# A gated cross-attention block in float32 halves: the FFN's low-rank weights side by side in one matmul of 272 columns

## The chip, the cores and the metric

The kernel runs on one core of a Trainium2 chip. The metric is the device time of one execution in microseconds (us), lower is better. The kernel before has a median of 825.57 us over 3 runs (824.78 to 827.47). The engines are called PE (TensorE), VectorE (DVE in rows), ScalarE (ACT), GpSimd (POOL) and SP, whose queue issues the transfers. PEld is PE's loading of weights.

## What is computed

Cut to what matters here; B = 8 sequences of 128 tokens, D = 512 features.

```python
# cross attention with 32 heads of 128, added to x through a tanh gate
x = x + tanh(g_xattn[0]) * xattn(layernorm(x), ctx_4096, ...)
# the FFN: a base linear layer, and a low-rank part of 8 experts of rank 16, two of them per token
xf = layernorm(x)
probs = softmax(xf @ W_router.T)                  # [1024, 8]
topk_probs, topk_idx = top_k(probs, 2)
topk_probs = topk_probs / sum(topk_probs)
combine = einsum('nk,nke->ne', topk_probs, one_hot(topk_idx))
h = einsum('nd,erd->ner', xf, A)                  # [1024, 8 * 16]
hw = h * combine[:, :, None]
out = xf @ W_base.T + b_base + einsum('ner,eor->no', hw, B) * 2
x = x + tanh(g_ffn[0]) * out
```

## The kernel before

Every engine has its own program, written out by hand, and the programs meet at semaphores alone (`wait_ge`, `then_inc`). An engine runs its program strictly in order, so the order of calls at the end of each engine's part is the schedule. Nothing in it is planned by a tool at build time.

Large products are taken in float32 precision by splitting each operand into a high part (the value copied to fp32r by ScalarE, names in `_hi`) and a low part (the rest, subtracted by VectorE, names in `_lo`). `three_passes` (L323) adds hi x hi, hi x lo and lo x hi into one PSUM bank. Each of the matmuls loads its stationary operand anew.

The part that the change touches is the end of the program. Up to there PE has projected queries, keys and values and run attention by a Strassen-like scheme of seven products (M1 to M7). What remains:

- **The output projection.** 56 units `output(n)` of 12 matmuls of 512 columns. Unit n reads `t_hl` and `s_hl` of slot n mod 4. SP loads `t_raw` and `s_raw`, ScalarE makes the high parts (`o_hi(n)`, L861) when output(n - 4) has freed the slot, and VectorE makes the low parts (`o_lo(n)`, L1179). `o_sum(i)` (VectorE, L1221) and `o_copy(i)` (ScalarE) bring finished products from PSUM to `ct`. The last, o_sum(5) and o_copy(6), come after output(47) and output(55).
- **Back to tokens.** `out_transposes(t)` (PE, L1561) turns batch t of `ct` round. `add_output(t)` (VectorE, L1231) adds it to x in `acc` and takes mean and variance (`mv`). For each pair of batches GpSimd computes 1/std (`rstd1`, L707), then `center(t)` (VectorE, L1238) writes the normalised `xn`, and GpSimd adds the bias `bb` to `acc` (`add_bias`, L713). `x1_transposes(t)` (PE, L1576) turns `xn` round, `tokens1_hi(t)` (ScalarE, L923) and `tokens1_lo(t)` (VectorE, L1245) split it into `x1_hi` and `x1_lo`. In the rows the latter two are called x_hi and x_lo.
- **The low-rank part,** in pairs g of batches 2g and 2g + 1. `lora(g)` (PE, L1585) multiplies both batches by the 136 columns of `lora_hi` and `lora_lo`: 128 of A, 8 of the router. Both batches of a pair share one PSUM bank (2 or 4). `routing(g)` (VectorE, L1261) is a chain of 19 small steps with one exponential on ScalarE in it (`router_exp`, L927), ended by the product `hw`. `hw_transposes(g)` (PE, L1605) writes it transposed into the same bank, `hwt_hi` and `hwt_lo` (ScalarE L931, VectorE L1293) split it.
- **The base part and the end.** `base(t)` (PE, L1599) is 12 matmuls of 512 columns, and `up(g)` (PE, L1611) adds three per batch from `hwt`. `finish(t)` (VectorE, L1297) adds the result to `acc`, SP stores it. The last batch is finished and stored in two halves.

The weights of the FFN are split on the way, `ffn_hi` and `ffn_lo` behind the units n of `LORA_AT`, `BASE_AT` and `UP_AT`, two later. All waits of one call stand in front of its first instruction, and whatever the engine has behind it waits too.

Of the kernel before, what the change touches and what calls it, by code (L numbers as in the profile page):

```python
# [6 lines left out]
F32R = mybir.dt.float32r  # L7
# [3 lines left out]
ALU = mybir.AluOpType  # L11
# [3 lines left out]
P = 128  # L15
# [64 lines left out]
ROUTE_SHIFTED = 3  # L80
ROUTE_STEPS = 19
# [4 lines left out]
def flamingo_block(nc, x, ctx_t, mask, gates, bias, ln_w, w_qk, w_v, w_o, w_base, w_lora, w_up, b_base, out):  # L86
# [4 lines left out]
    with stack:  # L91
# [69 lines left out]
        with third:  # L161
# [21 lines left out]
            lora_hi = sb("lora_hi", [P, DC, LW], F32R, on=third)  # L183
            lora_lo = sb("lora_lo", [P, DC, LW], F32R, on=third)
# [27 lines left out]
        ps_lora = [bank[n] for n in (2, 4, 2, 4)]  # L212
# [45 lines left out]
        lora_ps, route, lexp_ok, hw_ok = [sem(n) for n in ("lora_ps", "route", "lexp_ok", "hw_ok")]  # L258
# [465 lines left out]
        def _(act):  # L724
# [223 lines left out]
            def ffn_hi(n):  # L948
# [6 lines left out]
                if n - 2 == LORA_AT:  # L955
                    act.wait_ge(lora_in, 16)
                    act.activation(lora_hi[:, :, :], raw_lora[:, :, :], ACT.Copy).then_inc(ffn_hi_ok, 1)
# [9 lines left out]
            for n in range(FIRST_SPLIT, 51):  # L967
# [4 lines left out]
            tokens1_hi(0)  # L972
            o_hi(51)
            tokens1_hi(1)
            o_hi(52)
            o_hi(53)
            o_hi(54)
            tokens1_hi(2)
            o_hi(55)
            tokens1_hi(3)  # L980
            router_exp(0)
            hwt_hi(0)
            o_copy(NP - 1)
            router_exp(1)
# [3 lines left out]
            router_exp(2)  # L988
            tokens1_hi(6)
            tokens1_hi(7)  # L990
            hwt_hi(2)
            router_exp(3)
# [3 lines left out]
        def _(ve):  # L996
# [264 lines left out]
            def routing(g):  # L1261
                ve.wait_ge(lora_ps, g + 1)
                lora = ps_lora[g][:, 0:2 * LW].rearrange("p (b n) -> p b n", b=2)
                link(ve.tensor_copy(lg[:, :, :], lora[:, :, ER:LW]))
                link(ve.tensor_reduce(lmax[:, :], lg[:, :, :], AX.X, ALU.max))
                link(ve.tensor_tensor(lg[:, :, :], lg[:, :, :], spread(lmax[:, :], E), ALU.subtract))
                assert steps[0] == ROUTE_STEPS * g + ROUTE_SHIFTED
                ve.wait_ge(lexp_ok, g + 1)
# [18 lines left out]
                if g:  # L1287
# [3 lines left out]
                                 lora[:, :, 0:ER].rearrange("p b (e r) -> p b e r", e=E), weight, ALU.mult).then_inc(hw_ok, 1)  # L1291

            def hwt_lo(g):  # L1293
                ve.wait_ge(hwt_hi_ok, g + 1)
                lo(hwt[:, :, 1, :], ps_lora[g][:, 0:2 * P].rearrange("p (b n) -> p b n", b=2), hwt[:, :, 0, :]).then_inc(hwt_lo_ok, 1)
# [8 lines left out]
            def ffn_lo(n):  # L1304
# [15 lines left out]
            for n in range(FIRST_SPLIT, 45):  # L1320
# [6 lines left out]
            add_output(0)  # L1327
            add_output(1)
# [384 lines left out]
```

## Time and profile before

| | |
|---|---|
| median of 3 runs | 825.57 us (824.78 to 827.47) |
| the profiled execution | 826.02 us |
| its span, first to last instruction | 824.1 us |
| TensorE busy | 814.4 us (99%) |
| VectorE busy | 635.2 us (77%) |
| ScalarE busy | 495.7 us (60%) |
| GpSimd busy | 289.1 us (35%) |

The profile is of one execution. Times in its rows are us from the start of the span. Of the time of the execution, 1.9 us lie outside its span. Matmuls are pipelined and their ends are modelled, so their durations overlap and sum to more than the time they take. Busy time of an engine says nothing of whether it is waited for: that is seen from the chain of waits that ended last, and from what stood idle before a row.

### The profile page before, as it was taken

To read this page: it belongs to the slowest core of one execution; us is meant where nothing else is said; L and a number is where in the kernel's file an instruction comes from. 1 tells how busy PE (TensorE), PEld (TensorE's weight loads), DVE (VectorE), ACT (ScalarE), POOL (GpSimd) and SP (SyncE) were. 2 spreads that over 40 slices of the span, in tenths; PEclk is the share of its full clock that TensorE was granted. 3 is DMA by queue.
4 is the path that set the end of the run, shared out by engine and by line. 5 is a ranking of instruction groups with operands and counts; after the bars stand their busy time and mean duration, and the time that the engine had idled before them with its cause. 6 is when DMAs were issued, how large, how long until landed. Compare 5 with 4: busy or idle time off the path is not lost.

```text
span 824.1 us, 13080 instructions
## 1 busy us (share of the span) xinstructions
PE 814.4 (99%) x4318; PEld 692.9 (84%) x4318; DVE 635.2 (77%) x985; ACT 495.7 (60%) x1156; POOL 289.1 (35%) x309
## 2 busy tenths in 40 slices
PE   8999999999999999999999999999999899999998
PEld 7787887888888888888888888888888788887886
DVE  5976477557888888788888877987878677789676
ACT  4546655447666766666676666666677577666201
POOL 0213230002455365564654653644534300003230
PEclk9999999999999999999999999999999999999999
DMA  8465355688546664565566555645788899988002
GB/s 321 144 197 171 117 167 169 213 248 266 168 144 186 193 206 144 184 224 163 171 204 186 162 184 194 201 142 179 219 299 307 317 390 398 339 299 261 1 27 77
DMA packets 132594, 168.52 MB, mean 204 GB/s; under 512 B 9392, under 2 KB 84016, under 8 KB 132272
## 3 DMA queue, kind: packets, MB, share of 16 engines
q1 hardware_dynamic: 132528, 167.70, 62.3%
q8 instruction: 35, 0.57, 0.3%
q14 instruction: 31, 0.25, 0.1%
HBM read 111.04 MB, written 62.91 MB: 211 GB/s over the span
## 4 chain that ended last, share of the span: by engine, by line
PE 86%; DVE 6%; DMA 2%; ACT 2%; issue 2%; POOL 1%; SPq 0%; DVEq 0%; ACTq 0%; POOLq 0%
PE bank L327 69%; PE bank L1492 7%; PE bank L1509 6%; PE bank L1500 3%; DVE t_hl L998 1%; DMA raw_v<-in_w_v 1%; DVE s_hl L998 1%; DMA t_spill<-x_at 1%; DVE wv L998 1%; DVE stats L1002 1%; ACT t_hl L868 1%; ACT pr L857 0%; PE bank L1435 0%; POOL x_at L663 0%; PE bank L1579 0%
## 5 line engine op out<-in xcount | busy, mean ns | idle before, releaser
L327 PE MATMUL bank<-cb,wq 128*128 128x512 f32 x672 | 177.2, 399 | 0.0
L327 PE MATMUL bank<-xb,wq 128*128 128x512 f32 x672 | 177.2, 399 | 0.0
L327 PE MATMUL bank<-t_hl,s_hl 128*128 128x512 f32 x672 | 157.4, 392 | 2.6 <-DVE s_hl L998 2.6
L327 PE MATMUL bank<-wv,cb 128*128 128x512 f32 x672 | 154.6, 390 | 1.8 <-DVE wv L998 1.4
L327 PEld LDWEIGHTS bank<-wv,cb 128*128 128x128 f32 x672 | 125.5, 188 | 29.7 <-DVE wv L998 3.1
L327 PEld LDWEIGHTS bank<-t_hl,s_hl 128*128 128x128 f32 x672 | 124.8, 188 | 28.5 <-DVE s_hl L998 3.2
L652 POOL TENSOR_TENSOR bm<-bias_sb,mneg 128x512 f32<-128x512 f32 x64 | 75.1, 1173 | 202.8 <-DVE pr L1164 166.9
L327 PEld LDWEIGHTS bank<-cb,wq 128*128 128x128 f32 x672 | 121.8, 188 | 22.9
L327 PEld LDWEIGHTS bank<-xb,wq 128*128 128x128 f32 x672 | 121.7, 188 | 22.9
L857 ACT ACTIVATE pr<-pr,nmax 128x128 f32<-128x128 f32 x256 | 99.2, 394 | 8.8 <-DVE nmax L1166 8.8
L998 DVE TENSOR_TENSOR t_hl<-t_raw,t_hl 128x1024 fp32r<-128x1024 f32 x56 | 71.2, 1272 | 27.0 <-ACT t_hl L868 26.8
L868 ACT ACTIVATE t_hl<-t_raw 128x1024 fp32r<-128x1024 f32 x56 | 59.3, 1058 | 41.3 <-PE bank L327 29.9
L998 DVE TENSOR_TENSOR wq<-sq,wq 128x512 fp32r<-128x512 f32 x64 | 68.6, 1081 | 10.0 <-ACT wq L794 10.0
L1509 PEld LDWEIGHTS bank<-pt_sb,v_sb 128*128 128x128 f32 x512 | 66.9, 191 | 5.0
L998 DVE TENSOR_TENSOR wq<-raw,wq 128x512 fp32r<-128x512 f32 x48 | 38.5, 804 | 42.1 <-ACT wq L794 42.0
L1492 PE MATMUL bank<-k_sb,q_sb 128*128 128x128 f32 x512 | 67.6, 275 | 0.0
L1509 PE MATMUL bank<-pt_sb,v_sb 128*128 128x128 f32 x512 | 67.3, 274 | 0.0
L1492 PEld LDWEIGHTS bank<-k_sb,q_sb 128*128 128x128 f32 x512 | 62.5, 192 | 0.2
L794 ACT ACTIVATE wq<-sq 128x512 fp32r<-128x512 f32 x64 | 40.0, 627 | 26.0 <-PE bank L327 26.0
L1164 DVE TENSOR_TENSOR pr<-bank,bm 128x512 f32<-128x512 f32 x64 | 43.9, 686 | 10.1 <-PE bank L1492 10.1
L857 ACT ACTIVATION_READ_ACCUMULATOR pr<-pr,nmax 128x1 f32 x256 | 49.4, 193 | 0.0
L1177 DVE TENSOR_TENSOR pr<-pr,rinv 128x512 f32<-128x512 f32 x64 | 45.8, 716 | 2.2
(158 smaller groups left out, 1176.5 us busy)
## 6 DMA issues: line engine op xcount, KB each, us to landing
t_raw<-t_spill SPq DMA_DIRECT2D x56, 512.0 KB, 5.9
v_spill<-stage SPq DMA_DIRECT2D x64, 256.0 KB, 3.1
raw<-in_w_qk SPq DMA_DIRECT2D x32, 512.0 KB, 5.7
v_sb<-v_spill SPq DMA_DIRECT2D x64, 256.0 KB, 3.1
s_raw<-s_spill SPq DMA_DIRECT2D x56, 256.0 KB, 6.0
t_spill<-x_at SPq DMA_DIRECT2D x48, 256.0 KB, 3.3
s_piece<-in_w_o SPq DMA_DIRECT2D x64, 128.0 KB, 3.5
s_spill<-s_piece SPq DMA_DIRECT2D x32, 256.0 KB, 3.6
```

The source lines that it names most:

```text
L327: mm = pe.matmul(dst, a, b, start=first and n == 0, stop=last and n == total - 1, skip_group_check=True)
L652: pool.tensor_tensor(bm[:, :, :], head_bias, mneg[:, HALF * n:HALF * n + HALF, :], ALU.add).then_inc(bm_ok, 1)
L794: act.activation(wq[:, u % WRING, 0, :, :], wq_source(p, m), ACT.Copy).then_inc(wq_hi_ok, 1)
L857: last = act.activation(pr[:, s % 2, cols(k)], pr[:, s % 2, cols(k)], ACT.Exp, bias=nmax[:, k:k + 1], accum_out=sums[:, k:k + 1])
L868: act.activation(t_hl[n % ORING][:, 0, :, :], t_raw[n % ORING][:, :, :], ACT.Copy).then_inc(o_hi_ok, 1)
L998: return ve.tensor_tensor(dst, src, hi.bitcast(F32), ALU.subtract)
L1002: ve.bn_stats(stats[:, t, :], source(t)).then_inc(bn_sem, 1)
L1164: ve.tensor_tensor(pr[:, s % 2, :], ps_s[:, :], bm[:, :, :].rearrange("p b n -> p (b n)"), ALU.add).then_inc(scored, 1)
L1177: ve.tensor_tensor(own, own, rinv[:, :].unsqueeze(2).to_broadcast([P, HALF, P]), ALU.mult).then_inc(pr_ok, 1)
L1492: last = pe.matmul(ps_s[:, cols(k)], q_sb[:, j, cols(k)], k_sb[:, j, cols(k)], start=True, stop=True)
L1500: last = pe.transpose(ps_t[:, cols(k)], pr[:, s % 2, cols(k)], ident[:, :])
L1509: last = pe.matmul(ps_at[:, cols(k)], v_sb[:, s % VRING, k, :], pt_sb[:, cols(k)], start=True, stop=True)
```

## The change

The low-rank weights' two halves stand side by side in one tile `lora_hl` ([.., 2, 136]). Per batch and chunk of the features, the high part of the tokens is multiplied by both in one matmul of 272 columns, and the low part of the tokens by the high half in one of 136, which adds to the first half of the result. Each batch now has a PSUM bank of its own: banks 2 and 4 for pairs 0 to 2, banks 3 and 0 for pair 3. The second half of the result (x_hi times the low weights) is copied by ScalarE to a new tile `h_sum` (`low_part`), and VectorE adds it to the first half: the 8 router columns in front of the softmax, the 128 others while ScalarE computes the exponential. lora(1) and lora(2) wait until the bank pair has been read (hwt_lo_ok of the pair before), lora(3) for finish(3). `up` is called per batch. The programs of PE, VectorE and ScalarE are in another order from unit 41 on.

```diff
-            lora_hi = sb("lora_hi", [P, DC, LW], F32R, on=third)
-            lora_lo = sb("lora_lo", [P, DC, LW], F32R, on=third)
+            lora_hl = sb("lora_hl", [P, DC, 2, LW], F32R, on=third)
+            h_sum = sb("h_sum", [P, 2, 2, LW], on=third)
...
-        ps_lora = [bank[n] for n in (2, 4, 2, 4)]
+
+        ps_lora = [[bank[n] for n in pair] for pair in ((2, 4), (2, 4), (2, 4), (3, 0))]
...
+            def low_part(g):
+
+                act.wait_ge(lora_ps, g + 1)
+                if g >= 2:
+                    act.wait_ge(hw_ok, g - 1)
+                for k in range(2):
+                    act.activation(h_sum[:, g % 2, k, :], ps_lora[g][k][:, LW:2 * LW], ACT.Copy).then_inc(low_ok, 1)
...
             def routing(g):
                 ve.wait_ge(lora_ps, g + 1)
-                lora = ps_lora[g][:, 0:2 * LW].rearrange("p (b n) -> p b n", b=2)
-                link(ve.tensor_copy(lg[:, :, :], lora[:, :, ER:LW]))
+                ve.wait_ge(low_ok, 2 * g + 2)
+                low = h_sum[:, g % 2, :, :]
+                for k in range(2):
+                    link(ve.tensor_tensor(lg[:, k, :], ps_lora[g][k][:, ER:LW], low[:, k, ER:LW], ALU.add), wait=k == 1)
                 link(ve.tensor_reduce(lmax[:, :], lg[:, :, :], AX.X, ALU.max))
                 link(ve.tensor_tensor(lg[:, :, :], lg[:, :, :], spread(lmax[:, :], E), ALU.subtract))
                 assert steps[0] == ROUTE_STEPS * g + ROUTE_SHIFTED
+                for k in range(2):
+                    link(ve.tensor_tensor(low[:, k, 0:ER], ps_lora[g][k][:, 0:ER], low[:, k, 0:ER], ALU.add), wait=False)
                 ve.wait_ge(lexp_ok, g + 1)
...
                 ve.tensor_tensor(hw[:, :, :].rearrange("p b (e r) -> p b e r", e=E),
-                                 lora[:, :, 0:ER].rearrange("p b (e r) -> p b e r", e=E), weight, ALU.mult).then_inc(hw_ok, 1)
+                                 low[:, :, 0:ER].rearrange("p b (e r) -> p b e r", e=E), weight, ALU.mult).then_inc(hw_ok, 1)
...
             def lora(g):
                 pe.wait_ge(ffn_lo_ok, 1)
                 if g == 0:
                     pe.wait_ge(pt_ok, STEPS)
-                if g == 1:
                     pe.wait_ge(od_ok, 6)
-                if g >= 2:
-                    pe.wait_ge(hwt_lo_ok, g - 1)
+                elif g < 3:
+                    pe.wait_ge(hwt_lo_ok, g)
+                else:
+                    pe.wait_ge(y_ok, HALF)
                 for t in (2 * g, 2 * g + 1):
                     pe.wait_ge(x1t_lo_ok, t + 1)
-                    mm = three_passes(pe, ps_lora[g][:, LW * (t % 2):LW * (t % 2) + LW],
-                                      [(tok1, (lora_hi[:, c, :], lora_lo[:, c, :])) for c, tok1 in enumerate(tokens1(t))])
+                    own = ps_lora[g][t % 2]
+                    for c, (x_hi, x_lo) in enumerate(tokens1(t)):
+                        pe.matmul(own[:, 0:2 * LW], x_hi, lora_hl[:, c, :, :].rearrange("p w n -> p (w n)"), start=c == 0, stop=False,
+                                  skip_group_check=True)
+                        mm = pe.matmul(own[:, 0:LW], x_lo, lora_hl[:, c, 0, :], start=False, stop=c == DC - 1, skip_group_check=True)
                 mm.then_inc(lora_ps, 1)
```

PE's calls in the new order, from output(41) on:

```
out_transposes(0), output(41), output(42), out_transposes(1), out_transposes(2),
output(43), output(44), output(45), x1_transposes(0), output(46), output(47), x1_transposes(1),
output(48), out_transposes(3), output(49), lora(0), output(50), x1_transposes(2), output(51),
x1_transposes(3), output(52), hw_transposes(0), output(53), lora(1), output(54), output(55), base(0),
out_transposes(4), up(0), out_transposes(5), hw_transposes(1), base(1), up(1), out_transposes(6),
base(2), out_transposes(7), x1_transposes(4), up(2), x1_transposes(5), base(3), up(3),
x1_transposes(6), x1_transposes(7), lora(2), lora(3), base(4), base(5), hw_transposes(2), base(6),
base(7, (0, 1)), hw_transposes(3), up(4), up(5), base(7, (2, 3)), up(6), up(7)
```

The order of VectorE around o_sum(5) (the two instructions on `ct`), before; `t_hl` and `s_hl` are an o_lo, `xn` is a center, `x_lo` a tokens1_lo, `acc`, `stats`, `mv` an add_output:

```order
L1242 TENSOR_SCALAR xn<-acc,mv,scales 128x512
L998 TENSOR_TENSOR t_hl<-t_raw,t_hl 128x1024
L998 TENSOR_TENSOR s_hl<-s_raw,s_hl 128x512
L1229 TENSOR_TENSOR ct<-bank,ct 128x512 x2
L998 TENSOR_TENSOR t_hl<-t_raw,t_hl 128x1024
L998 TENSOR_TENSOR s_hl<-s_raw,s_hl 128x512
L1234 SCALAR_TENSOR_TENSOR acc<-bank,tg,acc 128x512
```

and now, from o_lo(49) on:

```order
L1012 TENSOR_TENSOR t_hl<-t_raw,t_hl 128x1024
L1012 TENSOR_TENSOR s_hl<-s_raw,s_hl 128x512
L1012 TENSOR_TENSOR x_lo<-bank,x_hi 128x512
L1256 TENSOR_SCALAR xn<-acc,mv,scales 128x512
L1012 TENSOR_TENSOR t_hl<-t_raw,t_hl 128x1024
L1012 TENSOR_TENSOR s_hl<-s_raw,s_hl 128x512
L1243 TENSOR_TENSOR ct<-bank,ct 128x512 x2
L1012 TENSOR_TENSOR t_hl<-t_raw,t_hl 128x1024
L1012 TENSOR_TENSOR s_hl<-s_raw,s_hl 128x512
L1012 TENSOR_TENSOR x_lo<-bank,x_hi 128x512
L1248 SCALAR_TENSOR_TENSOR acc<-bank,tg,acc 128x512
```

tokens1_lo(0) has come in front of center(1), o_lo(50) and o_sum(5), and tokens1_lo(1) in front of add_output(3).

VectorE in front of routing(0), before (its first instruction is the COPY):

```order
L1242 TENSOR_SCALAR xn<-acc,mv,scales 128x512
L998 TENSOR_TENSOR t_hl<-t_raw,t_hl 128x1024
L998 TENSOR_TENSOR s_hl<-s_raw,s_hl 128x512
L998 TENSOR_TENSOR x_lo<-bank,x_hi 128x512 x2
L998 TENSOR_TENSOR t_hl<-t_raw,t_hl 128x1024
L998 TENSOR_TENSOR s_hl<-s_raw,s_hl 128x512
L998 TENSOR_TENSOR x_lo<-bank,x_hi 128x512 x2
L1264 COPY lg<-bank 128x16
L1265 TENSOR_REDUCE lmax<-lg 128x2
```

and now:

```order
L1256 TENSOR_SCALAR xn<-acc,mv,scales 128x512
L1280 TENSOR_TENSOR lg<-bank,h_sum 128x8 x2
L1281 TENSOR_REDUCE lmax<-lg 128x2
L1282 TENSOR_TENSOR lg<-lg,lmax 128x16
L1285 TENSOR_TENSOR h_sum<-bank,h_sum 128x128 x2
L1287 TENSOR_REDUCE lsum<-lg 128x2
```

routing(0) follows center(3) at once; o_lo(54), o_lo(55), tokens1_lo(2) and tokens1_lo(3), which stood between them or before, come behind its end.

PE at the second half of lora(2), before, a matmul per kind, and then the same now:

```order
L327 MATMUL bank<-lora_hi,x_hi 128x136
L327 MATMUL bank<-lora_lo,x_hi 128x136
L327 MATMUL bank<-lora_hi,x_lo 128x136
L327 MATMUL bank<-lora_hi,x_hi 128x136
L327 MATMUL bank<-lora_lo,x_hi 128x136
L327 MATMUL bank<-lora_hi,x_lo 128x136
```

```order
L1618 MATMUL bank<-lora_hl,x_hi 128x272
L1620 MATMUL bank<-lora_hl,x_lo 128x136
L1618 MATMUL bank<-lora_hl,x_hi 128x272
L1620 MATMUL bank<-lora_hl,x_lo 128x136
```

Six matmuls for two chunks of the features have become four.

## Rows read from the trace of the kernel before

**Rows 1.** The page: TensorE's busy time, and the chain that ended last by engine.

```profile
PE 814.4 (99%) x4318; PEld 692.9 (84%) x4318; DVE 635.2 (77%) x985; ACT 495.7 (60%) x1156; POOL 289.1 (35%) x309
...
PE 86%; DVE 6%; DMA 2%; ACT 2%; issue 2%; POOL 1%; SPq 0%; DVEq 0%; ACTq 0%; POOLq 0%
```

**Rows 2.** Windows: busy time (instructions) of PE, PEld, DVE, ACT, POOL; clock, DMA.

```profile
756.00:770.00 14.00, 13.66 (x68) 10.70 (x67) 13.32 (x17) 7.29 (x10) 6.54 (x4) 1.00 0.27 89
770.00:820.00 50.00, 50.00 (x286) 43.10 (x285) 32.97 (x122) 5.78 (x14) 7.41 (x8) 1.00 0.09 32
```

**Rows 3.** Timeline of PE in lora(0): start, duration, instruction.

```profile
769.42 0.28 PE L327 MATMUL bank<-lora_lo,x_hi 128*128 128x136 f32 x1
...
771.88 0.28 PE L327 MATMUL bank<-lora_hi,x_lo 128*128 128x136 f32 x1
```

**Rows 4.** The chain that ended last, in order of time: start, time, what.

```profile
763.11 2.75 PE bank L327 x12
...
784.19 5.59 PE bank L327 x24
...
794.18 0.44 PE bank L1579 x4
```

**Rows 5.** The tile lora_hi: median durations (ns), first and last start.

```profile
L327 PE MATMUL bank<-lora_hi,x_hi x32: 226/275/310, 769.3 to 811.6; 128*128 128x136 f32 x32
...
L957 ACT ACTIVATE lora_hi<-raw_lora x1: 642/642/642, 717.3 to 717.3; 128x544 fp32r<-128x544 f32 x1
```

**Rows 6.** Timeline of DVE in routing(0): first step, behind the exponential, last.

```profile
772.59 0.16 DVE L1264 COPY lg<-bank 128x16 f32<-128x16 f32 x1
...
773.52 0.17 DVE L1269 TENSOR_REDUCE lsum<-lg 128x2 f32<-128x16 f32 x1 [0.36 <-ACT lg L929]
...
776.27 0.42 DVE L1290 TENSOR_TENSOR hw<-bank,comb 128x256 f32<-128x256 f32 x1
```

**Rows 7.** Timeline of ACT and DVE: hwt_hi(0) and hwt_lo(0).

```profile
777.94 0.38 ACT L935 ACTIVATE hwt<-bank 128x256 fp32r<-128x256 f32 x1 [4.53 <-PE bank L1608]
778.36 0.42 DVE L998 TENSOR_TENSOR hwt<-bank,hwt 128x256 fp32r<-128x256 f32 x1 [1.67 <-ACT hwt L935]
```

**Rows 8.** Timeline of DVE: o_lo(50), o_sum(5), add_output(3)'s end, center(2), (3), tokens1_lo(0), (1).

```profile
753.21 1.78 DVE L998 TENSOR_TENSOR s_hl<-s_raw,s_hl 128x512 fp32r<-128x512 f32 x1
754.91 1.27 DVE L1229 TENSOR_TENSOR ct<-bank,ct 128x512 f32<-128x512 f32 x2
...
759.35 0.18 DVE L1005 BATCH_NORM_AGGREGATE mv<-stats 128x2 f32<-128x6 f32 x1
...
761.85 0.55 DVE L1242 TENSOR_SCALAR xn<-acc,mv,scales 128x512 f32<-128x512 f32 x1 [0.61 <-POOL scales L711]
...
765.16 0.53 DVE L1242 TENSOR_SCALAR xn<-acc,mv,scales 128x512 f32<-128x512 f32 x1
...
768.46 1.27 DVE L998 TENSOR_TENSOR x_lo<-bank,x_hi 128x512 fp32r<-128x512 f32 x2
```

**Rows 9.** Timeline of PE: out_transposes(3), x1_transposes(2) and (3), the start of lora(0).

```profile
756.34 0.63 PE L1573 MATMUL bank<-ident,ct 128*128 128x128 f32 x4 [0.19 <-DVE ct L1229]
...
762.45 0.66 PE L1579 MATMUL bank<-ident,xn 128*128 128x128 f32 x4
...
765.75 0.66 PE L1579 MATMUL bank<-ident,xn 128*128 128x128 f32 x4
...
769.28 0.30 PE L327 MATMUL bank<-lora_hi,x_hi 128*128 128x136 f32 x1
```

**Rows 10.** Timeline at routing(2): GpSimd's two bias adds, and a step beside them.

```profile
801.33 2.78 POOL L716 TENSOR_TENSOR acc<-acc,bb 128x512 f32<-128x512 f32 x2 [0.66 <-DVE xn L1242]
...
802.02 0.86 DVE L1266 TENSOR_TENSOR lg<-lg,lmax 128x16 f32<-128x16 f32 x1
```

**Rows 11.** Timeline of PE: hw_transposes(0), and the last matmul.

```profile
777.52 0.38 PE L1608 MATMUL bank<-ident,hw 128*128 128x128 f32 x2
...
820.28 0.39 PE L327 MATMUL bank<-up_hi,hwt 128*128 128x512 f32 x1
```

More of the change, by code:

```diff
@@ L966, in _ @@
             act.wait_ge(gs_ok, 1)
-            for n in range(FIRST_SPLIT, 51):
+            for n in range(FIRST_SPLIT, 50):
                 o_hi(n)
@@ L972, in _ @@
             tokens1_hi(0)
+            o_hi(50)
             o_hi(51)
@@ L987, in _ @@
             tokens1_hi(5)
-            router_exp(2)
             tokens1_hi(6)
             tokens1_hi(7)
+            low_part(2)
+            router_exp(2)
+            low_part(3)
+            router_exp(3)
             hwt_hi(2)
-            router_exp(3)
             hwt_hi(3)
@@ L1319, in _ @@
             ve.wait_ge(consts_ok, E + 1)
-            for n in range(FIRST_SPLIT, 45):
+            for n in range(FIRST_SPLIT, 44):
                 o_lo(n)
@@ L1327, in _ @@
             add_output(0)
+            o_lo(44)
+            ffn_lo(44)
+            o_lo(45)
             add_output(1)
-            o_lo(45)
             o_lo(46)
             ffn_lo(46)
+            center(0)
+            o_lo(47)
             add_output(2)
-            o_lo(47)
             o_lo(48)
             ffn_lo(48)
-            center(0)
             o_lo(49)
+            tokens1_lo(0)
             center(1)
@@ L1341, in _ @@
             o_lo(51)
+            tokens1_lo(1)
             add_output(3)
@@ L1346, in _ @@
             center(3)
-            o_lo(54)
-            tokens1_lo(0)
-            tokens1_lo(1)
-            o_lo(55)
+            routing(0)
             tokens1_lo(2)
             tokens1_lo(3)
-            routing(0)
             hwt_lo(0)
+            o_lo(54)
+            o_lo(55)
             routing(1)
@@ L1359, in _ @@
             finish(1)
+            hwt_lo(1)
             center(4)
             center(5)
-            hwt_lo(1)
             add_output(6)
+            add_output(7)
+            finish(2)
             tokens1_lo(4)
-            tokens1_lo(5)
-            add_output(7)
             center(6)
             center(7)
-            routing(2)
-            finish(2)
+            tokens1_lo(5)
+            finish(3)
             tokens1_lo(6)
             tokens1_lo(7)
-            finish(3)
+            routing(2)
+            routing(3)
             hwt_lo(2)
-            routing(3)
             finish(4)
@@ L1630, in _ @@
             output(49)
+            lora(0)
             output(50)
@@ L1635, in _ @@
             output(52)
-            lora(0)
+            hw_transposes(0)
             output(53)
+            lora(1)
             output(54)
-            hw_transposes(0)
             output(55)
-            lora(1)
+            base(0)
             out_transposes(4)
+            up(0)
             out_transposes(5)
-            base(0)
+            hw_transposes(1)
             base(1)
-            hw_transposes(1)
-            up(0)
+            up(1)
+            out_transposes(6)
             base(2)
+            out_transposes(7)
             x1_transposes(4)
-            out_transposes(6)
+            up(2)
             x1_transposes(5)
-            out_transposes(7)
             base(3)
-            lora(2)
-            base(4)
-            up(1)
+            up(3)
             x1_transposes(6)
             x1_transposes(7)
+            lora(2)
+            lora(3)
+            base(4)
             base(5)
             hw_transposes(2)
-            lora(3)
             base(6)
-            up(2)
             base(7, (0, 1))
             hw_transposes(3)
+            up(4)
+            up(5)
             base(7, (2, 3))
-            up(3)
+            up(6)
+            up(7)
 def _layouts(x, ctx_4096, mask_BxSxS2_bk0, g_xattn, g_ffn, L0_xattn_position_bias, L0_xattn_ln_weight,
```

41 lines of the change are left out of this document (23 added, 18 removed).

## The prediction

> **What bounds the kernel now.** I read the page first: TensorE is busy for 814.4 of 824.1 us, and the chain that ended last is 86% TensorE [rows 1]. So the question is whether the PE instructions that go are on that chain, and whether anything starts to hold PE instead. The first edited line runs at 717.3 us [rows 5] and what PE executes differently begins behind it, so next come the windows from 756 us on [rows 2]. There PE is busy for 13.66 of 14 us and then for all of 50 us, and in the first of the two VectorE is at 13.32 of 14. The low-rank products lie on the path, and VectorE is nearly full ahead of them. As price of a matmul I take the distance between starts, because the modelled durations overlap. Of 136 columns: 22 starts in 2.46 us, 0.112 us each [rows 3]. Of 512 columns: 12 in 2.75 us in an output product (0.229), 24 in 5.59 us in a base product (0.233), mean 0.231; transposes of 128 columns: four in 0.44 us, 0.110 [rows 4]. 128 and 136 columns cost the same, so columns don't set that price; the weights loaded for each matmul are what they share.
>
> **Terms on PE.** Per batch the low-rank product has twelve matmuls of 136 columns, 96 in all: three kinds of 32 [rows 5]. It becomes four of 272 and four of 136. Two matmuls, each with its load of the same x_hi, turn into one: the gain is 32 x (2 x 0.112 - p). The trace has no p for 272 columns. From below it is 0.112, the price of 136. From above it is 0.224, two of them, and nothing is won. The straight line from 136 to 512 columns gives 0.112 + 136/376 x (0.231 - 0.112) = 0.155. I take the 512-column row, whose columns outlast the load as 272 do: at the granted clock of 1.00 [rows 2], 2.4 GHz, 512 columns are 0.213 us and 0.018 is added; 272 columns would be 0.113 + 0.018 = 0.131. Gain: 32 x 0.093 = 3.0 us, 0.74 per pair of batches; 3.6 at the lower end, 2.2 on the line, 0 at the upper end.
>
> The row of 136 columns says 0.112 us. The Trainium skill (TensorE: Matmul & The Clock Gate, section Back-to-back issue gap) gives an isolated matmul its columns over 2.4 GHz plus 2.5 ns: 0.059 us for 136, which this trace contradicts, and 0.116 for 272, by which the gain would be 3.5 us.
>
> **Terms off PE.** VectorE's copy of the logits becomes two small additions, and two of 128 columns are added while ScalarE computes the exponential, where VectorE idles for 0.36 us [rows 6]. The nearest rows, 16 columns and 256 columns, took 0.17 and 0.42 us [rows 6], so a pair takes 0.3 to 0.8; I add 0.1 for what hangs over. ScalarE gets eight copies of 136 columns, each at most the 0.38 us of 256 columns [rows 7]. It is busy 5.78 of 50 us there [rows 2]; the first pair runs while VectorE is still behind, the others before routing that PE asks for over 2 us later. The one tile for the weights changes no count. Splits that VectorE reaches up to 2 us later move their loads on SP's queue by as much, and PE reads the unit three outputs, 8.2 us, after its slot is free. I cost these at nothing; without that cover the 2 us would be PE's.
>
> **Waits, dated from the rows.** VectorE runs without a gap into o_sum(5) [rows 8], and the new order puts tokens1_lo(0) ahead of it: half of 1.27 us. o_sum(5) ends 0.64 late, and out_transposes(3), which began at 756.34, 0.16 behind it [rows 8, 9], now begins at 757.0. From there PE has 0.44, output(49) 2.75, lora(0) 8 x (0.131 + 0.112) = 1.95, then 2.75, 0.44, 2.75, 0.44, 2.75. It asks for hw_transposes(0) at 771.3.
>
> VectorE meanwhile: o_lo(51) and add_output(3) took from 756.18 to 759.53; with tokens1_lo(1), 0.64, and the 0.64 of before, add_output(3) ends at 760.8. From there to center(2) GpSimd's rstd1 takes 2.32, as from 759.53 to 761.85 [rows 8]: 763.1. To center(3) it is 3.31 as before, 766.4, and 0.46 more: routing(0) starts at 766.9. Before it was 772.59 [rows 6]; o_lo(54), o_lo(55), tokens1_lo(2) and (3) have moved behind it. Routing took 772.59 to 776.69, 4.10 us, plus the 0.1. GpSimd's bias add for batch 3 now starts beside it. Where two such adds ran beside routing(2), one step took 0.86 us instead of 0.17 [rows 10], so I add 0.7. hw is ready at 771.8, and PE waits 0.55 us. In exchange three waits go: x1_transposes(2) and (3) began 0.05 us behind the xn they read, and lora(0) behind tokens1_lo(0) [rows 8, 9]; all of these inputs are now over 0.9 us early.
>
> The row shows s_hl at 1.78 us beside the bias add [rows 8]. The Trainium skill (SBUF — State Buffer, section Who interferes with whom) says that a VectorE instruction with two SBUF inputs and a GpSimd one that reads SBUF shut each other out; the trace agrees, and by it the whole add, not only 0.7 us, could fall on routing(0).
>
> Behind hw_transposes(0) the old order had 42.76 us to the last matmul's start (777.52 to 820.28) [rows 11] with PE never idle [rows 2]. The new one has the same work there plus output(53) and (54), 5.5, less three pairs of batches, 2.2: 46.06. 771.85 + 46.06 = 817.9 against 820.28: **2.4 us less**.
>
> Does that stretch stay closed? lora(1) newly waits for hwt_lo(0): 771.85 + 0.14, ScalarE 0.38, and on VectorE tokens1_lo(2), (3) and 0.42 [rows 7], about 773.5. PE asks at 774.8; behind it in PE's queue stand output(54), (55) and all else. lora(3) newly waits for finish(3), and for tokens1_lo(6) and (7), which are ready while lora(2) runs 1.95 us. The last up waits for finish(5) and hwt_lo(3): from the start of up(5)'s last matmul 0.44 + 0.66 + 0.42 + 0.05 = 1.57 us, while PE has 0.23 + 1.39 = 1.62 of work. I allow 0.1 us. Sum: -2.3 us. finish(7) in halves and its stores end the kernel as before.
>
> The profiled execution took 826.02 us, 0.45 above the median, so in its terms the forecast is 823.7. In terms of the median it is 825.57 - 2.3 = **823.3 us**. 0.3% or 2.5 us is about what a measurement can tell from no change, so this lies just inside "same".
>
> **The rivals.**
> 1. PE is not held at out_transposes(3) and hw_transposes(0). For it: two of the steps beside the adds kept 0.17 us. Against: VectorE had no idle time in which the extra tokens1_lo could vanish. -2.3 - 0.64 - 0.55 = -3.5: 822.1.
> 2. 272 columns take their columns alone, 0.114 us. lora(0)'s share is lost in the wait; three pairs gain 3 x 8 x 0.017 = 0.4: 822.9. Against: 512 columns take more than their columns. The page's 0.116 is this case.
> 3. Merging wins nothing, 272 columns take 0.224. lora(0) is 0.74 longer and fills the wait, three pairs add 2.2: 825.6. Against: 136 columns cost no more than 128.
> 4. VectorE is 1 to 2 us later than dated at routing(0), by a second add in its way: 824.3 to 825.3.
> 5. Slower: the same place, gone further. PE needs hw two outputs sooner than before, with everything queued behind. PE waits there in the forecast already, so each us by which routing(0) begins later than 766.9 is one more us: at its old 772.59 it would be 5.7, and the time 829.0. From 2.3 us of slip on the gain is gone, from 4.8 us on it is slower by 0.3%. Against: o_lo(54), o_lo(55) and two tokens1_lo really are behind routing now.
>
> **How the numbers follow.** Forecast 0.50, rival 1 0.14, rival 2 0.12, rival 3 0.09, rival 4 0.10, rival 5 0.05. The forecast's own spread, p between 0.112 and 0.155 and the contention paid in part or in full, is 822.4 to 824.3. The bound of 2.5 us cuts it: 0.20 of its 0.50 is faster. Faster: 0.20 + 0.14 + 0.12 = 0.46. Slower: 0.05. Same: 0.49. The range takes in rivals 1 to 4: 822.0 to 825.6.
>
> **What would show it.** A 272-column matmul and the 136-column one behind it together 0.24 us; a wait of about 1.1 us on ct before out_transposes(3) and of 0.6 us on hw before hw_transposes(0); none at x1_transposes(2), (3) and at lora(0) to lora(3); the last matmul near 817.9. A pair at 0.22 or at 0.33 us would refute the price; routing(0) after 768, or PE idle behind 775, would refute the dates.

## The result, and the profile after

| | before | after |
|---|---|---|
| median (range, runs) | 825.03 us (824.05 to 827.47, 6) | 821.27 us (820.5 to 823.2, 6) |
| ratio, 95% interval | | 0.9952 [0.9941, 0.9964] |
| the profiled execution | 826.02 us | 821.64 us |
| its span | 824.1 us | 819.7 us |
| first out_transposes(0) to the last matmul's start | 88.39 us | 84.78 us |

The change makes the kernel 3.8 us faster (825.03 - 821.27), 0.5%. 823.3 us was forecast, with 822.0 as the lower end. The last line of the table is the ruler for all that follows, called the distance: the start of the last matmul less that of out_transposes(0), where the edited stretch begins on PE. For before it is 820.28 [rows 11] less 731.89, for after 815.90 less 731.12. It shortened by 3.61 us.

The page of after (the kernel with the change): busy time of the engines, and the chain that ended last by engine.

```profile
PE 810.5 (99%) x4286; PEld 689.2 (84%) x4286; DVE 634.9 (77%) x997; ACT 497.6 (61%) x1164; POOL 291.0 (35%) x309
...
PE 79%; DVE 9%; DMA 3%; POOL 3%; issue 2%; ACT 2%; SPq 1%; DVEq 0%; ACTq 0%; POOLq 0%
```

PE has 32 instructions less and 3.9 us less to do than in [rows 1]. The chain goes over VectorE for longer than there (9% for 6%), and it does so at the place on which the prediction turned.

The timeline of PE in after, at out_transposes(0), out_transposes(3) and lora(0) (start, duration, instruction):

```profile
731.12 0.60 PE L1593 MATMUL bank<-ident,ct 128*128 128x128 f32 x4
...
755.32 0.60 PE L1593 MATMUL bank<-ident,ct 128*128 128x128 f32 x4
...
758.63 0.23 PE L1620 MATMUL bank<-lora_hl,x_lo 128*128 128x136 f32 x1
758.70 0.33 PE L1618 MATMUL bank<-lora_hl,x_hi 128*128 128x272 f32 x1
...
760.06 0.22 PE L1620 MATMUL bank<-lora_hl,x_lo 128*128 128x136 f32 x1
...
760.29 0.23 PE L1620 MATMUL bank<-lora_hl,x_lo 128*128 128x136 f32 x1
```

From 758.63 to 760.29 there are seven pairs, 1.66 / 7 = 0.237 us each. Three matmuls of 136 columns took 0.336 [rows 3]. out_transposes(3) shows no wait in front of it, against 0.19 in [rows 9].

The same view, at hw_transposes(0), at the last ups and at the end:

```profile
767.72 1.99 PE L328 MATMUL bank<-t_hl,s_hl 128*128 128x512 f32 x8
770.11 0.44 PE L1632 MATMUL bank<-ident,hw 128*128 128x128 f32 x2 [0.40 <-DVE hw L1308]
...
814.30 0.39 PE L328 MATMUL bank<-base_hi,x_lo 128*128 128x512 f32 x1
814.67 0.47 PE L328 MATMUL bank<-up_hi,hwt 128*128 128x512 f32 x1
...
815.90 0.40 PE L328 MATMUL bank<-up_hi,hwt 128*128 128x512 f32 x1
```

PE waits 0.40 us for hw, and at up(6) a start comes 0.37 behind the one before it instead of 0.23, so 0.14 were waited there. (The 0.40 counts from the modelled end of what ran before. By starts, hw_transposes(0) comes 3.74 us behind x1_transposes(3), and 3.21 in a_defer below, where it waits for nothing: 0.53 us were lost there.) The view of waits lists the first alone: none at x1_transposes(2) and (3), none at lora(0) to lora(3).

What set the dates is on VectorE. Its timeline in after, over the same instructions as [rows 8] and then routing(0):

```profile
743.51 1.78 DVE L1012 TENSOR_TENSOR s_hl<-s_raw,s_hl 128x512 fp32r<-128x512 f32 x1
...
750.88 0.68 DVE L1012 TENSOR_TENSOR x_lo<-bank,x_hi 128x512 fp32r<-128x512 f32 x1
751.48 0.53 DVE L1256 TENSOR_SCALAR xn<-acc,mv,scales 128x512 f32<-128x512 f32 x1
751.93 1.21 DVE L1012 TENSOR_TENSOR t_hl<-t_raw,t_hl 128x1024 fp32r<-128x1024 f32 x1
753.07 0.68 DVE L1012 TENSOR_TENSOR s_hl<-s_raw,s_hl 128x512 fp32r<-128x512 f32 x1
753.67 1.28 DVE L1243 TENSOR_TENSOR ct<-bank,ct 128x512 f32<-128x512 f32 x2
...
764.96 0.23 DVE L1280 TENSOR_TENSOR lg<-bank,h_sum 128x8 f32<-128x8 f32 x2
765.22 0.17 DVE L1281 TENSOR_REDUCE lmax<-lg 128x2 f32<-128x16 f32 x1
765.42 1.02 DVE L1282 TENSOR_TENSOR lg<-lg,lmax 128x16 f32<-128x16 f32 x1
766.47 0.49 DVE L1285 TENSOR_TENSOR h_sum<-bank,h_sum 128x128 f32<-128x128 f32 x2
...
769.62 0.42 DVE L1308 TENSOR_TENSOR hw<-h_sum,comb 128x256 f32<-128x256 f32 x1
```

s_hl of o_lo(50) took 1.78 us in [rows 8] and takes 0.68 here. Beside [rows 8], before has one more long row of this kind, center(1)'s:

```profile
750.64 1.52 DVE L1242 TENSOR_SCALAR xn<-acc,mv,scales 128x512 f32<-128x512 f32 x1
```

The timelines of GpSimd go with these rows, in before:

```profile
749.06 2.81 POOL L716 TENSOR_TENSOR acc<-acc,bb 128x512 f32<-128x512 f32 x1 [7.96 <-DVE xn L1242]
752.24 2.21 POOL L716 TENSOR_TENSOR acc<-acc,bb 128x512 f32<-128x512 f32 x1 [0.37 <-DVE xn L1242]
```

and in after:

```profile
742.54 2.21 POOL L717 TENSOR_TENSOR acc<-acc,bb 128x512 f32<-128x512 f32 x1 [0.66 <-DVE xn L1256]
752.09 2.82 POOL L717 TENSOR_TENSOR acc<-acc,bb 128x512 f32<-128x512 f32 x1 [7.34 <-DVE xn L1256]
...
765.12 1.29 POOL L717 TENSOR_TENSOR acc<-acc,bb 128x512 f32<-128x512 f32 x1 [1.09 <-DVE xn L1256]
```

These are the bias adds of batches 0 and 1, and in after that of batch 3. An add that gets its turn at once takes 1.29 us. One of 2.2 or 2.8 begins beside VectorE's t_hl, an instruction with two SBUF inputs, and seems to do its work later: it ends some 1.24 us behind the start of a later VectorE instruction, and that one is held, which means here that its row is 1.0 to 1.1 us longer than others of its shape, or isn't. (GpSimd's own times are rough in a profile; what follows is read from VectorE's rows, and the runs below test it.) In before both did: add 0 ends at 751.87 and held xn (750.64, 1.52 us instead of 0.53), add 1 ends at 754.45 and held s_hl (753.21). In after add 1 ends at 754.91, so by the same 1.24 us it had its turn beside the first of the two ct instructions (753.67), one of whose two inputs is in PSUM, and that one was not held: two took 1.28 us, as the 1.27 of [rows 8].

Small steps of GpSimd are longer there too. These are the two steps of rstd1, of two columns each, beside VectorE's t_hl and s_hl, and the first of the two once more beside a finish:

```profile
758.97 1.11 POOL L711 TENSOR_SCALAR scales<-mv 128x2 f32<-128x2 f32 x1 [4.07 <-DVE mv L1019]
760.16 1.00 POOL L712 TENSOR_TENSOR scales<-scales,half_pow 128x2 f32<-128x2 f32 x1
...
787.25 0.23 POOL L711 TENSOR_SCALAR scales<-mv 128x2 f32<-128x2 f32 x1 [20.84 <-DVE mv L1019]
```

center(2) waits for the first two, on the chain below, and no run here took them out of VectorE's way.

The chain that ended last, in order of time, in after (start, time, what), over two of the holds to the end of routing(0):

```profile
762.88 1.70 DVE s_hl L1012
764.58 0.46 DVE xn L1256
...
765.42 1.03 DVE lg L1282
...
769.62 0.44 DVE hw L1308
770.06 0.04 issue
770.11 0.44 PE bank L1632 x2
```

From 727 us to here it is VectorE's, but for the two steps of GpSimd's rstd1; from here to the last matmul it is PE's. So PE's start at hw_transposes(0) hangs on VectorE.

### The profile page after: what moved, and what is told of

It is laid out like the page before. It is cut to its first block, busy times and chain, and to the rows that moved or that the text cites. A ratio compares the mean times of both kernels' runs of the same rounds, so it can differ in the third digit from the quotient of the medians.

```text
span 819.7 us, 13043 instructions
## 1 busy us (share of the span) xinstructions
PE 810.5 (99%) x4286; PEld 689.2 (84%) x4286; DVE 634.9 (77%) x997; ACT 497.6 (61%) x1164; POOL 291.0 (35%) x309
## 4 chain that ended last, share of the span: by engine, by line
PE 79%; DVE 9%; DMA 3%; POOL 3%; issue 2%; ACT 2%; SPq 1%; DVEq 0%; ACTq 0%; POOLq 0%
PE bank L328 63%; PE bank L1512 6%; PE bank L1529 6%; PE bank L1520 3%; DVE t_hl L1012 2%; DVE s_hl L1012 2%; DMA t_spill<-x_at 1%; DMA raw_v<-in_w_v 1%; POOL x_at L664 1%; ACT pr L858 1%; DVE stats L1016 1%; DMA t_raw<-t_spill 1%; DVE wv L1012 1%; ACT t_hl L869 1%; DMA s_piece<-in_w_o 1%
## 5 line engine op out<-in xcount | busy, mean ns | idle before, releaser
L1012 DVE TENSOR_TENSOR t_hl<-t_raw,t_hl 128x1024 fp32r<-128x1024 f32 x56 | 69.4, 1239 | 25.7 <-ACT t_hl L869 25.2
```

What stands on the lines that cost most here:

```text
L1012: return ve.tensor_tensor(dst, src, hi.bitcast(F32), ALU.subtract)
```

## The experiments

All were timed against the kernel before, in three batches: the first four rows with a median of before of 825.09 us (28 runs), the next four with 824.97 (16), the last three with 824.13 (9). "Distance" is the ruler above. What is called after here, the expectations call the changed kernel.

| run | median us (range, runs) | ratio [95%] | distance |
|---|---|---|---|
| m_old | 822.26 (821.48 to 823.71, 11) | 0.9965 [0.9954, 0.9976] | 86.11 |
| a_three | 823.78 (822.88 to 824.55, 12) | 0.9982 [0.9971, 0.9994] | 87.34 |
| a_defer | 819.83 (819.05 to 820.21, 6) | 0.9934 [0.9917, 0.9951] | 84.13 |
| b_defer | 823.77 (822.62 to 824.86, 12) | 0.9985 [0.9975, 0.9995] | 87.34 |
| a_nudge | 822.38 (821.04 to 823.45, 9) | 0.9966 [0.9956, 0.9977] | 84.90 |
| m_defer | 821.33 (820.91 to 822.22, 5) | 0.9957 [0.9943, 0.9971] | 84.80 |
| a_best | 820.95 (820.84 to 821.0, 5) | 0.9948 [0.9934, 0.9961] | 83.90 |
| a_wide | 821.75 (821.24 to 824.13, 7) | 0.9961 [0.9947, 0.9974] | 85.19 |
| after_again | 821.82 (820.67 to 822.19, 5) | 0.9962 [0.9948, 0.9976] | 84.87 |
| a_defer_again | 821.5 (819.45 to 821.57, 5) | 0.9960 [0.9946, 0.9973] | 84.18 |
| a_best_again | 820.3 (819.99 to 820.77, 5) | 0.9950 [0.9936, 0.9963] | 83.90 |

### The merged matmul in the old order, and the new order without it

m_old keeps the two-part matmul and `low_part`, and takes PE's, VectorE's and ScalarE's calls back to the order of before, with up per batch. On VectorE, for example:

```diff
-            for n in range(FIRST_SPLIT, 44):
+            for n in range(FIRST_SPLIT, 45):
                 o_lo(n)
                 ffn_lo(n)
```

> The 272-column matmuls, the bank per batch and the two additions, but every engine's calls in the order of the kernel before. Theory: the price of the low-rank products does nearly all of it. 32 pairs at 0.235 us for 32 triples at 3 x 0.112 are 3.2 us less on PE; VectorE is as late at out_transposes(3) and lora(0) as before, so those waits stay or grow by up to 0.4 us: 2.8 to 3.2 us under the kernel before, about 822, and 0.5 to 1.0 above the changed kernel. Rival: the order is needed, since lora(1) now waits for hwt_lo(0) and routing starts 0.7 us later behind ScalarE's copies. Then PE stands at hw_transposes(0), (2) or (3) for 1 us or more, and the gain is under 2 us.

a_three keeps the new order and splits the 272 columns:

```diff
-                        pe.matmul(own[:, 0:2 * LW], x_hi, lora_hl[:, c, :, :].rearrange("p w n -> p (w n)"), start=c == 0, stop=False,
-                                  skip_group_check=True)
+                        pe.matmul(own[:, 0:LW], x_hi, lora_hl[:, c, 0, :], start=c == 0, stop=False, skip_group_check=True)
+                        pe.matmul(own[:, LW:2 * LW], x_hi, lora_hl[:, c, 1, :], start=False, stop=False, skip_group_check=True)
```

> The changed kernel with its order, its banks and its additions, but the product of 272 columns as two matmuls of 136 columns again. Theory: PE gets 32 x (3 x 0.112 - 0.235) = 3.2 us more; lora(0)'s 0.8 of it fills the 0.40 us that PE waits at hw_transposes(0), so the time is 2.8 us above the changed kernel, about 824.1. Rival (the gain is the order's): under 1.5 us above it.

With three matmuls the distance is 87.34, so merging alone is worth 2.56 us (87.34 - 84.78), and 823.78 - 821.27 = 2.51 by the medians. PE has nothing to wait for at hw_transposes(0) in a_three; the longer lora(0) fills what after loses there. The price gain, 32 x (0.336 - 0.237) = 3.2 us, less those 0.53 is 2.6, which is the 2.56. Of after's 3.61 the other 1.05 is what a_three has over before: the new order.

m_old measures 86.11, 1.33 more than after. The timeline of its PE shows 0.83 of it in one place, in front of lora(3):

```profile
804.50 0.40 PE L328 MATMUL bank<-base_hi,x_lo 128*128 128x512 f32 x1
804.74 0.38 PE L1629 MATMUL bank<-ident,hw 128*128 128x128 f32 x2
805.95 0.36 PE L1615 MATMUL bank<-lora_hl,x_hi 128*128 128x272 f32 x1 [0.83 <-issue]
```

lora(3) has banks 3 and 0 now and waits for finish(3), which in the old order is only just done, at 805.85:

```profile
805.11 0.74 DVE L1318 SCALAR_TENSOR_TENSOR acc<-bank,tg,acc 128x512 f32<-128x512 f32 x1
```

The view names no releaser; of what lora(3) waits for, finish(3) is the last to end (tokens1_lo(7), in front of it on VectorE, ends at 805.19). On VectorE m_old has the holds of before, one on xn and one on s_hl:

```profile
748.77 1.52 DVE L1255 TENSOR_SCALAR xn<-acc,mv,scales 128x512 f32<-128x512 f32 x1
750.21 1.21 DVE L1011 TENSOR_TENSOR t_hl<-t_raw,t_hl 128x1024 fp32r<-128x1024 f32 x1
751.35 1.78 DVE L1011 TENSOR_TENSOR s_hl<-s_raw,s_hl 128x512 fp32r<-128x512 f32 x1
```

So the same sequence of VectorE instructions gave the same holds, here to the hundredth of a microsecond.

### The bias adds taken out of VectorE's way

a_defer changes GpSimd's program alone. The adds of batches 0 to 3 wait for routing(0)'s end, behind the rstd1 of both pairs:

```diff
-            for g in range(4):
+            for g in range(2):
+                rstd1(g)
+            pool.wait_ge(hw_ok, 1)
+            for g in range(2):
+                add_bias(g)
+            for g in range(2, 4):
                 rstd1(g)
                 add_bias(g)
```

> The changed kernel with GpSimd's bias adds of batches 0 to 3 held back until hw of the first pair is written, behind both of GpSimd's rstd1 steps. Theory: beside VectorE's instructions with two SBUF inputs each add costs VectorE about 1 us when it comes first. Without them s_hl stays at 0.68 us everywhere, the step of routing(0) that took 1.02 us takes 0.17, hw is ready 2 to 3 us earlier than PE asks, and the wait of 0.40 us goes: 0.4 us under the changed kernel, more in executions in which more adds come first, with a smaller spread. Rival: VectorE's lateness costs PE nothing: same time within 0.2 us.

b_defer is the same edit on the kernel before.

> The kernel before with the same bias adds held back in the same way. Theory: the two adds beside o_lo(49) and o_lo(50) made o_sum(5) 2.1 us late. Without them VectorE is early, and the waits of PE at out_transposes(3) (0.47 us), x1_transposes(2), (3) and lora(0) (0.38) go: 0.8 to 1.0 us under the kernel before, about 824.1. That would say that most of what the order won over my forecast is not an order's merit but one add that no longer blocks. Rival: the waits stay for another reason (loads, o_hi), time within 0.3 us of before.

The timeline of VectorE in a_defer, at o_sum(5) and in routing(0):

```profile
750.89 0.68 DVE L1017 TENSOR_TENSOR s_hl<-s_raw,s_hl 128x512 fp32r<-128x512 f32 x1
751.50 1.28 DVE L1248 TENSOR_TENSOR ct<-bank,ct 128x512 f32<-128x512 f32 x2
...
762.16 0.17 DVE L1287 TENSOR_TENSOR lg<-lg,lmax 128x16 f32<-128x16 f32 x1
```

The step that took 1.02 us in after takes 0.17, s_hl 0.68, and ct begins 21.45 us behind out_transposes(0) at 730.05, against 22.55 in after (753.67 - 731.12): 1.10 earlier, one hold. PE waits for nothing at hw_transposes(0), and the distance falls by 0.65 to 84.13: the 0.53 lost there and 0.1 before it. At up(6) nothing changes (a start 0.35 behind the one before it). The adds still hold VectorE, now behind hw, where it costs nothing:

```profile
770.72 1.77 DVE L1017 TENSOR_TENSOR s_hl<-s_raw,s_hl 128x512 fp32r<-128x512 f32 x1
772.42 2.30 DVE L1017 TENSOR_TENSOR t_hl<-t_raw,t_hl 128x1024 fp32r<-128x1024 f32 x1
```

The holds moved with the adds. In b_defer (out_transposes(0) at 731.21):

```profile
751.54 0.69 DVE L1003 TENSOR_TENSOR s_hl<-s_raw,s_hl 128x512 fp32r<-128x512 f32 x1
752.29 1.29 DVE L1234 TENSOR_TENSOR ct<-bank,ct 128x512 f32<-128x512 f32 x2
```

ct begins at 21.08 against 23.02 in before, 1.94 earlier, nearly two holds; PE waits for nothing; 87.34 is 1.05 below before. That is as much as the whole new order gives without the merging: **what a_three gains, b_defer gains with the order left alone**. Both stand at the same floor, PE's work with nothing to wait for, so the two gains don't add. Taking the adds away is enough to remove the waits of before, and so is the new order.

The two unheld numbers also price the added tokens1_lo(0). ct is at 21.45 with tokens1_lo(0) ahead of it, and at 21.08 without, where VectorE stood idle for some 0.15 in front of it (s_hl at 751.54 would have let it go at 752.14, and it began at 752.29): some 0.5 us, near the 0.64 of the prediction.

### The old order, merged, with the adds out of the way

> The 272-column matmuls in the order of the kernel before, with the bias adds of batches 0 to 3 held back until hw of the first pair. Theory: the order's worth is in two things, VectorE's adds in the way and lora(3)'s wait for finish(3) (0.83 us in the run with the old order). The first goes, the second stays: 0.8 to 1.0 us under m_old, about 821.3, which is the time of the changed kernel. Rival: the new order wins something of its own beyond these: over 1 us slower than the changed kernel.

m_defer measures 84.80, the same as after (84.78), with the median 0.06 us apart. It still has 0.85 us of wait at lora(3) and nothing else. Merged and in the old order, one edit on GpSimd brings as much as the new order did. Three pairs of versions now differ by the adds alone, which cost 88.39 - 87.34 = 1.05 us in before, 86.11 - 84.80 = 1.31 in m_old, and 84.78 - 84.13 = 0.65 in after. With the adds away, the new order is worth 84.80 - 84.13 = 0.67. A kernel with no wait left, a_best below, has 83.90: the old order is 0.90 above it, by its wait at lora(3), and the new one 0.23, by the one at up(6).

### Which VectorE instruction gets held

Before and after differ in how long add 1 was delayed: 2.21 us in one, 2.82 in the other. One guess was that GpSimd answers late after a long idle time (0.37 us in front of one add, 7.34 in front of the other). a_nudge puts a tiny instruction before the add of batch 1, so that it is not idle:

```diff
+            nudge = sb("nudge", [P, 2], on=third)
...
+                    if t == 1:
+                        pool.wait_ge(x1t_lo_ok, 1)
+                        pool.tensor_scalar(nudge[:, :], half_pow[:, 0, 0:2], 0.0, 0.0, ALU.add, ALU.add)
                     pool.wait_ge(x1n_ok, t + 1)
```

> The changed kernel with one more tiny GpSimd operation of 2 columns, placed just ahead of the bias add of batch 1 (it waits for tokens1_lo(0)). In the traces so far an add that GpSimd starts after more than 7 us of idleness lets two instructions of VectorE pass and meets the third (2.8 us long), one that starts after about 1 us meets the second (2.2 us). In the changed kernel the third is o_sum(5), which reads PSUM and isn't held. Theory: with GpSimd awake the add meets s_hl of o_lo(50) again, that takes 1.78 us, o_sum(5) is 1.1 us later, PE waits 0.8 us at out_transposes(3) and somewhat more at hw_transposes(0): 0.8 to 1.2 us above the changed kernel, back towards my forecast. Rival: which instruction is held doesn't depend on GpSimd's idleness: s_hl(50) stays at 0.68 us and the time is that of the changed kernel within 0.2 us.

The timeline of GpSimd in a_nudge:

```profile
752.27 2.19 POOL L719 TENSOR_SCALAR nudge<-half_pow 128x2 f32<-128x2 f32 x1 [6.90 <-DVE x_lo L1016]
754.43 1.30 POOL L721 TENSOR_TENSOR acc<-acc,bb 128x512 f32<-128x512 f32 x1
```

The theory failed. The tiny instruction on two columns took 2.19 us itself, over VectorE's xn, t_hl and s_hl, and ended 0.17 behind the start of ct (754.29); the add behind it ran free. s_hl was not held, and the distance stayed (84.90). The median, 822.38, is 1.1 above that of after, as the theory had it, but the trace shows neither the hold nor the wait that should have made it, and medians of the same kernel differ by more between batches (a_defer's two, below). GpSimd being idle was thus not separated from the order of VectorE's instructions, and why GpSimd gets in at the first change of instruction in one place and at the second in another stays open.

### A second width

a_wide lets the low part of the tokens meet both halves as well (272 columns), which adds the product low x low that the others leave out.

```diff
-                        mm = pe.matmul(own[:, 0:LW], x_lo, lora_hl[:, c, 0, :], start=False, stop=c == DC - 1, skip_group_check=True)
+                        mm = pe.matmul(own[:, 0:2 * LW], x_lo, lora_hl[:, c, :, :].rearrange("p w n -> p (w n)"), start=False,
+                                       stop=c == DC - 1, skip_group_check=True)
```

> The changed kernel with the low part of the tokens multiplied by both halves too (lo x lo is added, which the reference's accuracy doesn't need): 32 more times 136 columns, no more weight loads. It asks what sets the 0.235 us of a pair. If the weight loads do (2 x 0.112), the pair stays under 0.25 us and the time within 0.3 us of the changed kernel. If the columns plus a fixed addition do (2 x 0.131), the pair takes 0.26 us and the time rises by 0.5 to 0.8 us. If columns alone did, a pair would be 0.17 now and 0.23 then, which the 0.235 already denies.

The timeline of its PE in lora(0), first and last start of sixteen:

```profile
758.28 0.29 PE L1618 MATMUL bank<-lora_hl,x_hi 128*128 128x272 f32 x1
...
760.17 0.29 PE L1620 MATMUL bank<-lora_hl,x_lo 128*128 128x272 f32 x1
```

15 steps in 1.89 us, 0.126 us for a matmul of 272 columns, which at 2.4 GHz are 0.113: 0.013 is added. By that price a pair of 272 and 136 would be 0.126 + 0.112 = 0.238, and it is 0.237. A pair of 272 and 272 is 0.252, 32 x 0.015 = 0.48 more, less 0.14 that the wait for hw gives up (0.26 instead of 0.40): 0.34, where the distance grew by 0.41. The pair came out between the two forecasts (under 0.25, and 0.26): the rows fit columns plus a fixed addition, but of 0.013 us and not 0.018. The medians (821.75 and 821.27, of two batches) can't tell the forecasts apart.

### The end of the program, and repeats

a_best is a_defer with base(7) whole, so that both of its last groups stand between up(5) and up(6):

```diff
             base(6)
-            base(7, (0, 1))
             hw_transposes(3)
             up(4)
             up(5)
-            base(7, (2, 3))
+            base(7)
             up(6)
```

> The deferred bias adds, and at the end hw_transposes(3), up(4), up(5) in front of the whole of base(7) instead of in its middle, so that 2.8 instead of 1.4 us of PE work cover finish(5) and hwt_lo(3). hw(3) is ready at 808.9 and hw_transposes(3) would come at 810.2 in the changed kernel's times, so it waits for nothing. Theory: PE's 0.14 us in front of up(6) goes: 0.1 to 0.2 us under a_defer, 1 us or more under the changed kernel. Rival: hw_transposes(3) or up(4) now waits: same as a_defer or slower.

Its up(6) starts 0.22 us behind the matmul in front of it, where after's starts 0.37 behind:

```profile
814.00 0.39 PE L328 MATMUL bank<-base_hi,x_lo 128*128 128x512 f32 x1
814.22 0.39 PE L328 MATMUL bank<-up_hi,hwt 128*128 128x512 f32 x1
```

The start behind that one comes 0.23 later, where in after it came 0.31 later (814.98), so the wait at up(6) cost 0.2 us and not 0.14. The distance fell by as much, to 83.90, but the median, 820.95, stood above a_defer's 819.83. The two were not timed in the same batch, so after, a_defer and a_best were run again in one.

> The changed kernel, unaltered, beside the two best ones on one chip. In the traces so far the start of out_transposes(0), up to which all these kernels execute the same instructions but for one tile's layout, lay between 729.9 and 731.9 us, which is as much as the whole order is worth. Theory: this is chance of the single execution; from out_transposes(0) to the last matmul it is 84.8 us again, while the start of out_transposes(0) differs from the 731.1 of the first trace. Rival: the start belongs to the build: 731.1 again within 0.2 us, and the medians hold the same offset (821.3).

> The kernel with the deferred bias adds, unaltered. Theory: 84.1 us from out_transposes(0) to the last matmul, 0.65 less than the changed kernel; the 1.4 us between the medians of the first comparison (819.8 and 821.3) were for the rest chance of the executions, so the median is now 0.4 to 0.9 us under that of after_again. Rival: the median is 819.8 again and 1.4 us under the changed kernel.

> The kernel with the deferred bias adds and the other end, unaltered. Theory: 83.9 us from out_transposes(0) to the last matmul and a median 0.7 to 1.1 us under after_again, 0 to 0.4 us under a_defer_again. Rival: it is 1 us slower than a_defer again, as its first median was (820.95 against 819.83), so its new end costs something that the trace doesn't show.

The distances repeat: 84.87, 84.18 and 83.90 against 84.78, 84.13 and 83.90. The medians don't as closely: a_defer came out at 821.5 and a_best at 820.3, the other way round. Two expectations on medians failed: a_defer_again was to be 0.4 to 0.9 under after_again and is 0.3 under it, a_best_again 0.7 to 1.1 and is 1.5. What varies is ahead of the edited stretch: out_transposes(0) starts anywhere from 729.62 us (a_defer_again) to 731.89 (before), and for the same kernel at 731.12 and 731.67 (after) or 731.46 and 730.45 (a_best). a_best is the best of these versions by the distance, 0.9 to 1.0 us below after; by the medians of the shared batch it is 821.82 - 820.3 = 1.5, and the intervals overlap (0.9950 [0.9936, 0.9963] and 0.9962 [0.9948, 0.9976]).

## Why the prediction was wrong

By its steps, on the ruler: it put the last matmul at 817.9, 86.0 us behind out_transposes(0), and it came at 84.78.

- **The price of 272 columns.** Right in kind, near in size: 0.125 us (0.237 - 0.112) instead of 0.131, so 3.2 us gained for 3.0. The bound below (0.112) and the straight line (0.155) were both off by more. Rival 2, the columns alone at 0.114, was too low, rival 3 is refuted (a pair at 0.336 would have left nothing).
- **"VectorE runs without a gap into o_sum(5)... o_sum(5) ends 0.64 late, and out_transposes(3) now begins at 757.0."** This is the step that failed. o_sum(5)'s end was dated 24.93 us behind out_transposes(0) and came at 23.83, 1.10 earlier: one hold. out_transposes(3) was dated 25.11 and came at 24.20 without a wait: 0.91 of the 1.24 us by which the distance is off (0.06 came from there to hw_transposes(0), 0.27 behind it). The added tokens1_lo was really there, but the two holds of 1.0 and 1.1 us that xn and s_hl carry in before were taken over as if they belonged to those instructions. They belong to a meeting of GpSimd's add with VectorE's instruction, and the new order changed which one they meet: one of the adds is paid beside o_lo(47), one falls beside a ct that was not held. a_defer and b_defer show it by taking the adds away. Why the add met ct here, and not s_hl as in before, stays open.
- **routing(0) and hw_transposes(0).** 0.7 us of contention was added for one step and it was 0.85 (1.02 instead of 0.17). Routing took 5.08 us from 764.96 to the end of hw, and 4.9 was forecast. PE lost 0.53 us to hw by starts (0.40 in the view of waits), and 0.55 was forecast. From out_transposes(3) to hw_transposes(0) it was 14.79 us, forecast 14.85.
- **Three waits go, the rest stays closed.** Right: x1_transposes(2), (3) and lora(0) to lora(3) wait for nothing, and up(6) cost 0.2 for the 0.1 allowed. From hw_transposes(0) to the last matmul it was 45.79 us, forecast 46.06 and 0.1 more; half of the difference is the price, 24 pairs at 0.006.
- **What was costed at nothing** cost PE nothing that shows: ScalarE's eight copies, the moved splits and loads.
- **The sum and its base.** Of the 2.03 us between 823.3 and 821.27, 1.34 is the distance (86.02 and the 0.1 allowed, less 84.78) and 0.54 is the median of before, 825.57 of three runs against 825.03 of six: that part is chance. The remaining 0.15 is less than what the part ahead varies.
- **The rivals and the range.** Rival 1, PE not held at the two places, was nearest (822.1): it had the right place and half of the mechanism, namely that steps beside an add sometimes go unheld. Its argument against, that VectorE had no idle time in which the extra step could vanish, was true and beside the point, since a held instruction counts as busy. Its number is near in part by luck: of its two waits only the first was gone. The range's low end was this rival alone, with p at its middle; with p as it is, 0.2 lower. Without the 0.54 of before's median the time would have been 821.8, still below it.

Beside VectorE's holds stands this case's row for xn too: 1.52 us in before and m_old, 0.53 to 0.55 elsewhere, with one large SBUF input. The Trainium skill (SBUF — State Buffer, section Who interferes with whom) says that a VectorE instruction with two SBUF inputs contends with a GpSimd one that reads SBUF, and that one with a single SBUF input does so only in the modes that use both ports, which tensor_scalar can enter. The trace agrees for s_hl (1.78 against 0.68 us), the routing step (1.02 against 0.17) and ct, which has one input in SBUF and kept its 1.28; in which mode xn ran no run here shows, though its starts are 0.45 us apart where those of s_hl, with as many elements, are 0.60. The prediction used this for the one step in routing and did not ask of every held row whether it would be held again.

## What to carry to other kernels

A row that is 1 us longer than its twins on the same tile and shape is a meeting, not a price: before a row of the old trace is carried into a new order, subtract what it owes to the neighbour, find which instruction of the new order stands in its place, and keep both outcomes in the range. Moving the other engine's work (here two loops of GpSimd's program) can bring as much as a new order of the whole schedule. And compare traces by a distance that starts at the edit, since here it repeats within 0.1 us where medians of the same kernel, of five and six runs in two batches, differ by up to 1.7.

## What the runs showed of the chip

- At a granted clock of 1.00, a matmul of 272 columns of these float32 halves, each with its load of weights, costs 0.126 us in a row of them, and one of 136 costs 0.112: twice the columns for an eighth more.
- GpSimd can be shut out over several VectorE instructions in a row, not one. An instruction on two columns lasted 2.19 us, where one like it took 0.23, and an add of 128x512 took 1.29, 2.2 or 2.8 us by what ran beside it. Held in turn, a VectorE instruction of 512 or 1024 columns lost 1.0 to 1.1 us, and one of 16 columns 0.6 to 0.85 (1.02 us in after, 0.86 in [rows 10] and 0.80 in m_old, instead of 0.17).
- The same kernel reaches the same point of its program up to 1.0 us earlier or later from one execution to the next (731.46 and 730.45 in a_best and its repeat), and kernels that are the same up to there (but for the layout of one tile) differ by up to 2.3 us.
